# Folding a carried state's first decay into the lead's matmul sums, in a fused recurrence and FFN kernel on eight cores

## The chip, the cores and the metric

The kernel runs on the 8 cores of one Trainium2 chip, one launch, no traffic between cores. The time is the device time in microseconds of the slowest core. Each core has five engines with queues of their own: TensorE (PE), VectorE (DVE), ScalarE (ACT), GpSimd (POOL) and SyncE (SP, which here only issues DMAs). They meet through semaphores. SBUF and PSUM are the on-chip memories; PSUM has eight banks of 512 float32 per partition, and matmul results land there.

## The reference, cut to what matters

The input x is 4 sequences of 512 tokens with 128 features. The output is `x + s * g`, where both branches start from the layer norm of x:

```
xn = layernorm(x)
x_in, z = split(xn @ W_in)                     # 256 channels each
u  = silu(conv4(x_in) + conv_b)                # causal, 4 taps
B, C = split(u @ W_x)                          # 16 states each
dt = softplus(u @ W_dt + b_dt)
h_t = exp(-dt_t * exp(A_log)) * h_(t-1) + dt_t * u_t * B_t     # 256 channels x 16 states
s  = ((sum over states of h_t * C_t + u * D) * silu(z)) @ W_out
g  = silu(quant(gelu(quant(xn) @ quant(w_fc).T + b_fc)) @ quant(w_proj).T + b_proj)
```

`quant` rounds each block of 32 values to 3 mantissa bits below the power of two of the block's largest magnitude.

## The kernel before, in words

**Split.** Each core owns 256 tokens, half of a sequence. For the second half it also needs the state at the end of the first half. So every core works on two stretches of 256 tokens: the *lead* (the 256 tokens before its own; zeros for a first half) and its *own* tokens. Of the lead only the final state is wanted, and that needs no scan. For each state n it is a sum over lead tokens of `exp(-a_n * (sum of dt over later tokens)) * dt * u * B`, with a_n = exp(A_log). The sum of dt over later tokens is a triangular matmul into PSUM bank 0, called AFTER: L818 to L820 multiply `dts_lead` by `later` and `minus`, matrices of -1, so AFTER holds the negative sum.

**Lead, per state.** ACT makes `decay` = exp(AFTER * a_n) (L415, 16 of them, 512 elements each). DVE multiplies it by dt*u (called `weigh`, L630, two states alone and then seven pairs), and PE contracts it with B over the tokens (L843, `state`). After eight states ACT scales the result by `carry`, 0 or 1 (L422, `leave`), and PE turns it (L851, `turn_left`). DVE's `enter` (L650) multiplies this carried state by `first` = exp(-a_n * dt of the own stretch's first token), which ACT has made (L429). `carried` (L657) adds the result to the first token's input term in `dbu`, so that the scan can start from zero.

**Own tokens, per state.** POOL makes `dbu` = dt*u*B (two alone, then seven pairs, L347 and L353). ACT makes the decay factors in one of four PSUM banks (`own_decay`, L437). DVE scans (L664). Then the states split: states 0 to 3 are turned by PE and scaled by C on ACT; states 9, 14 and 15 are multiplied by C on DVE; the nine others on POOL (L367), behind its rounding of the FFN's hidden values (L358, L361). PE sums everything in PSUM (L891, L904, L955, L961), and DVE multiplies by silu(z) (L703, L708). PE applies W_out (L971, L976), and DVE applies the gate and the residual.

**B and C rows.** PE projects B to rows, DVE copies them to `b_rows` (L597), and SP then issues 16 DMAs that spread each row over all partitions. `c_rows` is copied on ACT and spread by 12 DMAs. POOL waits for B's in `dbu`.

**FFN beside it.** DVE finds block magnitudes in three steps, `largest`, `power`, `rounder` (L560, L554, L557): for w_fc into `wam`/`wmg`, for x into `xam`/`xmg`, both in SBUF, and for w_proj in a PSUM bank. POOL adds and subtracts the rounding constants for w_fc and x (L330 to L338), DVE for w_proj (L622, L624). PE turns the rounded w_fc and x (L807), and DVE copies both out of PSUM in the middle of the lead (L640, L641). ACT's Gelu writes `hid` in the middle of the scans, and DVE and POOL round it.

**The front.** Before the first real matmul PE multiplies a matrix of ones: 9 matmuls, then 8 small transposes that spread the conv taps and b_dt over the partitions (L726), then 7 more of ones (L722, `FILL = (9, 7)`). Then it turns xn of the lead (L746), projects it (L753) and convolves by matmuls (L758). The order on each engine is the order of the code; nothing is scheduled.

Of the kernel before, what the change touches and what calls it, by code (L numbers as in the profile page):

```python
# [8 lines left out]
ALU = mybir.AluOpType  # L9
# [20 lines left out]
FILL = (9, 7)  # L30
# [40 lines left out]
WP_ACT, LEFT_B_ACT, HQ_ACT = 5, 6, 14  # L71
C_ACT = {9: 0, 13: 1}
# [3 lines left out]
def build_program():  # L76
# [16 lines left out]
    with ctx:  # L93
        def sb(name, shape, dt=F32):
            return ctx.enter_context(nc.sbuf_tensor(name, shape, dt))

        def sem(name):
# [27 lines left out]
        minus = sb("minus", [P, P])  # L125
# [13 lines left out]
        wam = sb("wam", [P, HID // QB])  # L139
# [26 lines left out]
        first = sb("first", [P, NH, NS])  # L166
# [30 lines left out]
        s_xsum, s_diag_d = sem("s_xsum"), sem("s_diag_d")  # L197
# [4 lines left out]
        s_xmg, s_ones = sem("s_xmg"), sem("s_ones")  # L202
# [3 lines left out]
        s_weighed, s_lefts, s_carried, s_scan, s_hc = (  # L206
            sem("s_weighed"), sem("s_lefts"), sem("s_carried"), sem("s_scan"), sem("s_hc"))
# [5 lines left out]
        s_dts_lead, s_dts, s_aexp, s_first, s_zero = (  # L213
            sem("s_dts_lead"), sem("s_dts"), sem("s_aexp"), sem("s_first"), sem("s_zero"))
# [31 lines left out]
        lefts = [ps[:, bank, T:T + NS].rearrange("p (h n) -> p h n", h=NH) for bank in (1, 4)]  # L246
# [59 lines left out]
        def _(pool):  # L306
# [9 lines left out]
            pool.affine_select(out=later[:, :], in_=minus[:, :], compare_op=ALU.is_gt, fill=0.0, base=0,  # L316
# [5 lines left out]
            pool.wait_ge(s_xn, 2 * TB)  # L322
            for j in range(NH):
# [9 lines left out]
                               ALU.subtract).then_inc(s_wq[0], 1)  # L333
            pool.wait_ge(s_xn, 2 * TB)
# [36 lines left out]
        def _(act):  # L371
# [54 lines left out]
            act.wait_ge(s_aneg, 1)  # L426
# [45 lines left out]
            act.wait_ge(s_lefts, 1)  # L472
# [33 lines left out]
        def _(v):  # L506
# [101 lines left out]

            v.wait_ge(p_xcT, 1)
# [8 lines left out]


            linked()  # L620
            v.wait_ge(s_b_rows, 1)
            link(v.tensor_tensor(blocks(wpsum), blocks(wp[:, :]), spread(wpm[1]), ALU.add))  # L622
            linked()
            v.tensor_tensor(blocks(wq[:, 1, :]), blocks(wpsum), spread(wpmg[:, :]), ALU.subtract).then_inc(s_wq[1], 1)  # L624
# [12 lines left out]

            v.wait_ge(p_wqT, 1)
            v.wait_ge(p_xqT, 1)
            v.tensor_copy(wqT[:, 0, :], ps[:, FFN_T[0], :].bitcast(BF16)[:, 0:HID]).then_inc(s_wqT[0], 1)  # L640
            v.tensor_copy(flat(xqT[:, :, :]), ps[:, FFN_T[0], :].bitcast(BF16)[:, HID:HID + TB * P]).then_inc(s_xqT, 1)  # L641
# [11 lines left out]
            def carried(g, some):  # L653
                n = slice(g * GROUP + some.start, g * GROUP + some.stop)
                v.wait_ge(s_dbu, n.stop // 2 + 1)
                v.wait_ge(s_lefts, g + 1)
                v.tensor_tensor(dbu[:, n, :, 0], dbu[:, n, :, 0], lefts[g][:, :, some].rearrange("p h n -> p n h"),  # L657
                                ALU.add).then_inc(s_carried, 1)

            def scan(n):  # L660

                v.wait_ge(s_carried, 1 if n < GROUP // 2 else 2 if n < GROUP else 3)
# [11 lines left out]
            enter(0)  # L674
            carried(0, slice(0, GROUP // 2))
            for n in range(LAST):
                if n == GROUP // 2:
                    carried(0, slice(GROUP // 2, GROUP))
                if n == GROUP:
                    enter(1)  # L680
                    carried(1, slice(0, GROUP))
# [37 lines left out]
        def _(pe):  # L719
# [11 lines left out]
            fill(FILL[0], T)  # L731
# [9 lines left out]
            fill(FILL[1], T)  # L741
# [286 lines left out]
```

## Time and profile before

| | us |
|---|---|
| median of 2 runs (lowest, highest) | 62.37 (62.21, 62.53) |
| profiled execution, its own time | 61.87 |
| its span, slowest core (core 6) | 60.3 |
| spans of the eight cores | 59.1 to 60.3 |

| engine | busy us | share of the span |
|---|---|---|
| PE | 52.1 | 86% |
| DVE | 48.0 | 80% |
| ACT | 43.6 | 72% |
| POOL | 40.5 | 67% |

The span runs from the first to the last instruction of a core; the time has some 1.6 us around it. The chain that ended last gives PE 32%, ACT 29%, POOL 12%, DVE 4% and 16% to "issue". It passes from PE's front through ACT's decays to POOL's multiplications. No engine is the bound for the whole span, so what a change is worth has to be read stage by stage.

### The profile page before, as it was taken

The numbers are of one execution on the slowest core, as the hardware profiler recorded it, in microseconds if no ns is written. First come the engines' busy times: TensorE is split into PE (matmuls) and PEld (weight loads), VectorE is DVE, ScalarE is ACT, GpSimd is POOL, SyncE is SP. The second block draws the span as 40 slices with busy tenths as digits, with TensorE's granted clock in tenths as the row PEclk, the third lists the DMA queues.
The fourth block names the chain that finished last, engine by engine and source line by source line (L and its number), as shares of the span: only waits on it lengthen the run. The fifth ranks groups of instructions, "written<-read, shape, count | busy, mean of one in ns | idle before, by whom it ended". The sixth has DMA issues, their size and how long they took to land.

```text
span 60.3 us, 1194 instructions; the slowest of 8 cores (59.1 to 60.3 us)
## 1 busy us (share of the span) xinstructions
PE 52.1 (86%) x294; PEld 35.4 (59%) x294; DVE 48.0 (80%) x88; ACT 43.6 (72%) x81; POOL 40.5 (67%) x37
## 2 busy tenths in 40 slices
PE   0999959999999977999999949969999978879910
PEld 0668557888888932444474415345667858766900
DVE  1047638885889999999989988899898999997560
ACT  0910096639779999999999999999999899704000
POOL 2700005000799899999999999999999999980000
PEclk9999999999999999999999999999999999999999
DMA  0536978100004555555400555554000000000003
GB/s 0 135 111 178 194 209 277 50 0 0 5 0 146 203 182 179 183 184 181 145 10 16 191 174 173 169 169 152 0 11 0 0 0 0 0 5 0 0 0 87
DMA packets 5254, 5.61 MB, mean 93 GB/s; under 512 B 512, under 2 KB 4736, under 8 KB 5248
## 3 DMA queue, kind: packets, MB, share of 16 engines
q1 hardware_dynamic: 4960, 5.46, 29.5%
q10 hardware_dynamic: 288, 0.08, 0.6%
q8 instruction: 2, 0.03, 0.2%
q14 instruction: 4, 0.03, 0.2%
HBM read 1.74 MB, written 0.13 MB: 31 GB/s over the span
## 4 chain that ended last, share of the span: by engine, by line
PE 32%; ACT 29%; issue 16%; POOL 12%; DVE 4%; POOLq 3%; ACTq 0%; DVEq 0%
POOL hs L367 12%; ACT decay L415 11%; PE ps L722 6%; PE ps L758 6%; ACT ps L437 5%; PE ps L726 3%; PE ps L779 3%; PE ps L794 3%; POOLq L93 3%; ACT L476 2%; ACT L409 2%; DVE hs L664 2%; PE ps L753 2%; PE ps L955 2%; ACT hid L476 2%
## 5 line engine op out<-in xcount | busy, mean ns | idle before, releaser
L664 DVE TENSOR_TENSOR_SCAN hs<-ps,dbu 128x512 f32<-128x512 f32 x16 | 18.6, 1208 | 0.8 <-ACT ps L437 0.4
L353 POOL TENSOR_TENSOR dbu<-dtu,b_all 128x1024 f32<-128x1024 f32 x7 | 16.3, 2367 | 0.0
L843 PE MATMUL ps<-hs,lead_b 128*8 128x256 f32 x64 | 14.5, 379 | 0.7 <-DVE hs L630 0.7
L367 POOL TENSOR_TENSOR hs<-hs,c_all 128x512 f32<-128x512 f32 x9 | 11.1, 1271 | 0.0
L843 PEld LDWEIGHTS ps<-hs,lead_b 128*8 128x8 f32 x64 | 5.5, 89 | 8.8 <-issue 1.7
L437 ACT ACTIVATE ps<-dts,aneg 128x510 f32<-128x510 f32 x16 | 10.5, 673 | 0.0
L415 ACT ACTIVATE decay<-ps,aexp 128x512 f32<-128x512 f32 x16 | 9.4, 736 | 0.1
L630 DVE TENSOR_TENSOR hs<-decay,ps 128x1024 f32<-128x1024 f32 (+1 forms) x9 | 9.3, 1096 | 0.0
L891 PE MATMUL ps<-ident,hs 128*128 128x128 f32 x40 | 4.9, 274 | 0.4 <-POOL hs L367 0.4
L324 POOL TENSOR_TENSOR diag_d<-ident,cols_s 128x128 f32<-128x128 f32 x2 | 0.8, 400 | 6.6 <-DVE xn L538 6.6
L722 PE MATMUL ps<-warm 128*128 128x256 bf16 x16 | 3.8, 416 | 1.6 <-DVE warm L517 1.6
L891 PEld LDWEIGHTS ps<-ident,hs 128*128 128x128 f32 x40 | 4.3, 141 | 0.6 <-issue 0.6
L330 POOL TENSOR_TENSOR wsum<-wf_s,wmg 128x512 f32<-128x512 f32 x1 | 1.0, 1049 | 5.1 <-DVE wmg L557 5.1
L726 PE MATMUL ps<-ident,cols_s 128*128 128x128 f32 x18 | 3.7, 343 | 0.7 <-ACT hqT L491 0.7
L904 PE MATMUL ps<-scaled,ident 128*128 128x512 f32 x8 | 4.2, 602 | 0.0
L758 PE MATMUL ps<-xnT,wk 128*128 128x256 f32 x16 | 3.9, 378 | 0.0
L722 PEld LDWEIGHTS ps<-warm 128*128 128x128 bf16 x16 | 2.2, 144 | 2.4 <-issue 1.6
L726 PEld LDWEIGHTS ps<-ident,cols_s 128*128 128x128 f32 x18 | 2.7, 175 | 1.5 <-issue 1.3
L572 DVE SCALAR_TENSOR_TENSOR xc<-ps,cols_s,xc 128x256 f32<-128x256 f32 (+3 forms) x6 | 2.9, 482 | 0.6
L460 ACT ACTIVATE scaled<-ps,c_rows 128x256 f32<-128x256 f32 x8 | 3.3, 456 | 0.0
L758 PEld LDWEIGHTS ps<-xnT,wk 128*128 128x128 f32 x16 | 2.9, 189 | 0.4
L383 ACT ACTIVATE xnT<-ps 128x256 f32<-128x256 f32 x2 | 0.8, 384 | 3.3 <-PE ps L746 3.3
(130 smaller groups left out, 95.1 us busy)
## 6 DMA issues: line engine op xcount, KB each, us to landing
b_all<-b_rows SPq DMA_DIRECT2D x16, 128.0 KB
c_all<-c_rows SPq DMA_DIRECT2D x12, 128.0 KB
wd_s<-wd SPq DMA_DIRECT2D x1, 528.0 KB, 6.3
xt<-x_seq SPq DMA_DIRECT2D x2, 128.0 KB, 2.2
wf_s<-wf SPq DMA_DIRECT2D x1, 256.0 KB, 2.9
wp_s<-wp SPq DMA_DIRECT2D x1, 256.0 KB, 6.5
wz_s<-wz SPq DMA_DIRECT2D x1, 256.0 KB, 6.7
win_s<-w_in SPq DMA_DIRECT2D x1, 128.0 KB, 3.5
```

The costliest lines, as they stand in the source:

```text
L353: pool.tensor_tensor(dbu[:, n, :, :], dtu[:, :, :].unsqueeze(1).broadcast_to([P, 2, NH, T]), b_all[:, n, :].unsqueeze(2).broadcast_to([P, ...
L367: pool.tensor_tensor(hs[:, n, :, :], hs[:, n, :, :], c_all[:, n, :].unsqueeze(1).broadcast_to([P, NH, T]), ALU.mult).then_inc(s_hc_pool, 1)
L415: act.activation(decay[:, n % E_SLOTS, :], ps[:, AFTER, :], ACT.Exp, scale=aexp[:, n:n + 1]).then_inc(s_decay, 1)
L437: act.activation(halves(ps[:, bank, :])[:, :, 1:T], dts[:, :, 1:T], ACT.Exp, scale=aneg[:, n:n + 1]).then_inc(s_da, 1)
L630: v.tensor_tensor(weighed[:, n:n + count, :], decay[:, slot:slot + count, :], ps[:, DTU, :].unsqueeze(1).broadcast_to([P, count, TB * DI]) ...
L664: v.tensor_tensor_scan(flat(hs[:, n, :, :]), ps[:, DECAY_BANK[n % len(DECAY_BANK)], :], flat(dbu[:, n, :, :]), 0.0, ALU.mult, ALU.add).the ...
L722: pe.matmul(ps[:, CONV[1], 0:width], warm[:, 0:P], warm[:, 0:width], start=True, stop=True)
L726: return pe.matmul(dst, column.broadcast_to([P, P]), ident[:, :], is_transpose=True, start=start, stop=False, skip_group_check=True)
L758: mm = pe.matmul(ps[:, CONV[h], 0:T], wk[:, k, :], xnT[:, k + h * T:k + (h + 1) * T], start=(k == 0), stop=(k == TAPS - 1))
L843: mm = pe.matmul(ps[0:GROUP, STATE[g], 0:DI], lead_b[:, a, n * GROUP:(n + 1) * GROUP], weighed[:, n, a * DI:(a + 1) * DI], start=(n % GROU ...
L891: mm = pe.matmul(ps[:, Y_T, at:at + P], src[:, j, a * P:(a + 1) * P], ident[:, :], is_transpose=True, start=False, stop=last, skip_group_c ...
L904: pe.matmul(ps[:, Y_T, :], ident[:, :], scaled[:, i % 2, :], start=(i == 0), stop=False, skip_group_check=True).then_inc(p_yT, 1)
```

## The change

1. **The sums hold the own first step.** `minus` becomes `every`, a matrix of +1, and `later` is made from it, so AFTER is positive. Four more transposes add the own first token's dt to every row of AFTER. ACT's decays use `aneg` as their scale, so `aneg` is made before them. With that the carried state already has its first decay: `first` and `enter` are gone, `carried` reads the turned state in PSUM directly, and it is two instructions (eight states each) where it was three.
2. **Scratch in PSUM.** `wam` and `xam` move from SBUF to bank 0 (`wfm`, `xam`), before AFTER is written there. The AFTER matmuls so wait for `s_xmg`.
3. **w_proj's rounding sums on DVE** stand before dt*u and `lead_b`, no longer behind them.
4. **The FFN operands' copies** (`wqT`, `xqT`) move from DVE to ACT, behind decay 7.
5. **The second group of matmuls of ones** (7) is gone: `FILL = 9`.
6. **POOL's `diag_d`** no longer waits for xn. POOL still does both roundings of w_fc and x.

```diff
-FILL = (9, 7)
+FILL = 9
+FFN_ACT = 7
-        wam = sb("wam", [P, HID // QB])
-        xam = sb("xam", [P, TB * DM // QB])
+        wfm = ps[:, 0, 0:HID // QB]
+        xam = ps[:, 0, 2 * NS:2 * NS + TB * DM // QB]
...
-            pool.memset(minus[:, :], -1.0).then_inc(s_fill, 1)
+            pool.memset(every[:, :], 1.0).then_inc(s_fill, 1)
...
-            pool.wait_ge(s_xn, 2 * TB)
             for j in range(NH):
                 pool.tensor_tensor(diag_d[:, j, :], ident[:, :], d_skip[:, j:j + 1].broadcast_to([P, P]),
...
             act.activation(aexp[:, :], a_log, ACT.Exp).then_inc(s_aexp, 1)
             act.wait_ge(s_aexp, 1)
+            act.activation(aneg[:, :], aexp[:, :], ACT.Copy, scale=-1.0).then_inc(s_aneg, 1)
+            act.wait_ge(s_aneg, 1)
             act.wait_ge(p_after, 1)
...
-                               scale=aexp[:, n:n + 1]).then_inc(s_decay, 1)
-            act.activation(aneg[:, :], aexp[:, :], ACT.Copy, scale=-1.0).then_inc(s_aneg, 1)
+                               scale=aneg[:, n:n + 1]).then_inc(s_decay, 1)
+                if n == FFN_ACT:
+
+                    act.wait_ge(p_wqT, 1)
+                    act.wait_ge(p_xqT, 1)
+                    act.activation(wqT[:, 0, :], ps[:, FFN_T[0], :].bitcast(BF16)[:, 0:HID], ACT.Copy).then_inc(s_wqT[0], 1)
+                    act.activation(flat(xqT[:, :, :]), ps[:, FFN_T[0], :].bitcast(BF16)[:, HID:HID + TB * P],
+                                   ACT.Copy).then_inc(s_xqT, 1)
...
-            for j in range(NH):
-                act.activation(first[:, j, :], aneg[:, :], ACT.Exp, scale=dts[:, j, 0:1]).then_inc(s_first, 1)
...
-            def enter(g):
+            def carried(g):
 
                 n = slice(g * GROUP, (g + 1) * GROUP)
+                v.wait_ge(s_dbu, n.stop // 2 + 1)
                 v.wait_ge(p_left, g + 1)
-                v.wait_ge(s_first, NH)
-                v.tensor_tensor(lefts[g], ps[:, LEFT[g], 0:NH * GROUP].rearrange("p (h n) -> p h n", h=NH),
-                                first[:, :, n], ALU.mult).then_inc(s_lefts, 1)
...
+                v.tensor_tensor(dbu[:, n, :, 0], dbu[:, n, :, 0],
+                                ps[:, LEFT[g], 0:NH * GROUP].rearrange("p (h n) -> p n h", h=NH),
                                 ALU.add).then_inc(s_carried, 1)
...
-            fill(FILL[0], T)
+            fill(FILL, T)
...
-            fill(FILL[1], T)
...
+            pe.wait_ge(s_xmg, 1)
+            pe.matmul(ps[:, AFTER, 0:DI], later[:, :], dts_lead[:, 0, :], start=True, stop=False, skip_group_check=True)
+            pe.matmul(ps[:, AFTER, 0:DI], every[:, :], dts_lead[:, 1, :], start=False, stop=False, skip_group_check=True)
+            pe.matmul(ps[:, AFTER, DI:2 * DI], later[:, :], dts_lead[:, 1, :], start=False, stop=False, skip_group_check=True)
+            pe.wait_ge(s_dts, NH)
+            for a in range(TB):
+                for j in range(NH):
+                    at = a * DI + j * P
+                    mm = spread_column(ps[:, AFTER, at:at + P], dts[:, j, 0:1], False)
+            mm.then_inc(p_after, 1)
```

On PE, the front and the lead's sums, before (`warm` is the matrix of ones):

```order
L722 MATMUL ps<-warm 128x256 x9
L726 MATMUL ps<-ident,cols_s 128x128 x8
L722 MATMUL ps<-warm 128x256 x7
L746 MATMUL ps<-ident,xn 128x128 x2
L753 MATMUL ps<-xnT,win_s 128x256
```

and now:

```order
L711 MATMUL ps<-warm 128x256 x9
L715 MATMUL ps<-ident,cols_s 128x128 x8
L734 MATMUL ps<-ident,xn 128x128 x2
L741 MATMUL ps<-xnT,win_s 128x256
L746 MATMUL ps<-xnT,wk 128x256 x2
```

The turning of xn follows the small transposes directly.

On ACT, the lead, before (`left` is the carried state, `dts` dt of the own tokens):

```order
L409 ACTIVATE aexp<-cols_s 128x16
L415 ACTIVATE decay<-ps,aexp 128x512 x16
L417 ACTIVATE aneg<-aexp 128x16
L422 ACTIVATE left<-ps,cols_s 8x256
L429 ACTIVATE first<-aneg,dts 128x16 x2
L434 ACTIVATE ps<-ident 128x2
L437 ACTIVATE ps<-dts,aneg 128x2x255
```

and now:

```order
L408 ACTIVATE aexp<-cols_s 128x16
L410 ACTIVATE aneg<-aexp 128x16
L416 ACTIVATE decay<-ps,aneg 128x512 x8
L422 ACTIVATE wqT<-ps 128x512
L423 ACTIVATE xqT<-ps 128x256
L416 ACTIVATE decay<-ps,aneg 128x512 x8
L429 ACTIVATE left<-ps,cols_s 8x256
L438 ACTIVATE ps<-ident 128x2
L441 ACTIVATE ps<-dts,aneg 128x2x255
```

`aneg` has moved ahead of the decays, the two copies stand between them, and `first` is gone.

On DVE, from B's rows to the scans, before:

```order
L611 TENSOR_TENSOR ps<-ps,dts_lead 128x512
L615 COPY lead_b<-ps 128x2x8 x2
L622 TENSOR_TENSOR ps<-wp_s,ps 128x512
L624 TENSOR_TENSOR wq<-ps,wpmg 128x512
L630 TENSOR_TENSOR hs<-decay,ps 128x512 x2
L640 COPY wqT<-ps 128x512
L641 COPY xqT<-ps 128x256
L630 TENSOR_TENSOR hs<-decay,ps 128x1024 x7
L650 TENSOR_TENSOR ps<-ps,first 128x16
L657 TENSOR_TENSOR dbu<-dbu,ps 128x8
L664 SCALAR_TENSOR_TENSOR hs<-ps,dbu 128x512 x4
```

and now:

```order
L616 TENSOR_TENSOR ps<-wp_s,ps 128x512
L618 TENSOR_TENSOR wq<-ps,wpmg 128x512
L623 TENSOR_TENSOR ps<-ps,dts_lead 128x512
L627 COPY lead_b<-ps 128x2x8 x2
L635 TENSOR_TENSOR hs<-decay,ps 128x512 x2
L635 TENSOR_TENSOR hs<-decay,ps 128x1024 x7
L650 TENSOR_TENSOR dbu<-dbu,ps 128x16
L658 SCALAR_TENSOR_TENSOR hs<-ps,dbu 128x512 x4
```

DVE's row of weighings is no longer broken by copies, and one small instruction stands between it and the scans.

## Rows read from the trace of the kernel before

**Rows 1.** Spans of the cores: fastest and slowest.
```profile
core 4: 59.1 us, clock 1.000
...
core 6: 60.3 us, clock 1.000
```

**Rows 2.** Timeline of PE, core 6, the front: start, duration, operation, count, [idle before].
```profile
5.40 1.70 PE L722 MATMUL ps<-warm 128*128 128x256 bf16 x7
6.90 0.63 PE L746 MATMUL ps<-ident,xn 128*128 128x128 f32 x2
8.16 0.67 PE L753 MATMUL ps<-xnT,win_s 128*128 128x256 f32 x2 [0.62 <-ACT xnT L383]
...
10.61 0.60 PE L753 MATMUL ps<-xnT,win_s 128*128 128x259 f32 x2
```

**Rows 3.** Timeline of PE on core 4 (first row) and core 1 (second).
```profile
5.97 0.38 PE L746 MATMUL ps<-ident,xn 128*128 128x128 f32 x2
...
4.08 1.71 PE L726 MATMUL ps<-ident,cols_s 128*128 128x128 f32 x8 [0.40 <-DMA cols_s<-cols]
```

**Rows 4.** Timeline of DVE, core 6: normalised x, then block magnitudes and B's rows.
```profile
5.10 0.60 DVE L538 TENSOR_SCALAR xn<-xt,mv,rstd 128x128 f32<-128x128 f32 x2
...
14.27 0.18 DVE L554 TENSOR_SCALAR wam<-wam 128x16 int32<-128x16 int32 x1
14.96 0.17 DVE L557 TENSOR_SCALAR wmg<-wam 128x16 f32<-128x16 f32 x1 [0.52 <-DVE wam L554]
...
15.60 0.76 DVE L554 TENSOR_SCALAR xam<-xam 128x8 int32<-128x8 int32 x1
16.46 0.17 DVE L557 TENSOR_SCALAR xmg<-xam 128x8 f32<-128x8 f32 x1
16.57 0.42 DVE L597 COPY b_rows<-ps 128x256 f32<-128x256 f32 x1
...
17.97 0.18 DVE L554 TENSOR_SCALAR ps<-ps 128x16 int32<-128x16 int32 x1
18.26 0.18 DVE L557 TENSOR_SCALAR ps<-ps 128x16 f32<-128x16 f32 x1
```

**Rows 5.** Timeline of ACT, core 6: the lead, then a copy and what follows it.
```profile
19.25 0.22 ACT L409 ACTIVATE aexp<-cols_s 128x16 f32<-128x16 f32 x1
19.61 9.37 ACT L415 ACTIVATE decay<-ps,aexp 128x512 f32<-128x512 f32 x16
...
39.07 0.59 ACT L488 ACTIVATE wqT<-ps 128x512 bf16<-128x512 bf16 x1
39.55 0.70 ACT L437 ACTIVATE ps<-dts,aneg 128x510 f32<-128x510 f32 x1
```

**Rows 6.** Timeline of DVE, core 6: end of the lead, scans, hidden magnitudes, the tail.
```profile
22.37 8.00 DVE L630 TENSOR_TENSOR hs<-decay,ps 128x1024 f32<-128x1024 f32 x7
...
30.95 4.57 DVE L664 TENSOR_TENSOR_SCAN hs<-ps,dbu 128x512 f32<-128x512 f32 x4 [0.17 <-DVE dbu L657]
...
37.44 0.19 DVE L557 TENSOR_SCALAR hmg<-ps 128x32 f32<-128x32 f32 x1
...
47.51 4.56 DVE L664 TENSOR_TENSOR_SCAN hs<-ps,dbu 128x512 f32<-128x512 f32 x4
...
54.70 0.75 DVE L703 TENSOR_TENSOR hs<-hs,ps 128x256 f32<-128x256 f32 x2
55.83 0.75 DVE L708 TENSOR_TENSOR yg<-sz,ps 128x256 f32<-128x256 f32 x2 [0.38 <-PE ps L961]
```

**Rows 7.** Timeline of POOL, core 6.
```profile
15.28 1.05 POOL L330 TENSOR_TENSOR wsum<-wf_s,wmg 128x512 f32<-128x512 f32 x1 [5.13 <-DVE wmg L557]
...
18.83 1.27 POOL L343 TENSOR_TENSOR dtu<-dts,xc 128x512 f32<-128x512 f32 x1
...
38.98 1.93 POOL L358 TENSOR_TENSOR hsum<-hid,hmg 128x1024 f32<-128x1024 f32 x1
...
42.93 11.11 POOL L367 TENSOR_TENSOR hs<-hs,c_all 128x512 f32<-128x512 f32 x9
```

More of the change, by code:

```diff
@@ L124, in build_program @@
         warm = sb("warm", [P, T], BF16)
-        minus = sb("minus", [P, P])
+        every = sb("every", [P, P])
         later = sb("later", [P, P])
@@ L312, in _ @@
             pool.tensor_copy(identb[:, :], ident[:, :]).then_inc(s_identb, 1)
-            pool.memset(minus[:, :], -1.0).then_inc(s_fill, 1)
+            pool.memset(every[:, :], 1.0).then_inc(s_fill, 1)
             pool.memset(lead_b[:, :, :], 0.0).then_inc(s_fill, 1)
             pool.wait_ge(s_fill, 2)
-            pool.affine_select(out=later[:, :], in_=minus[:, :], compare_op=ALU.is_gt, fill=0.0, base=0,
+            pool.affine_select(out=later[:, :], in_=every[:, :], compare_op=ALU.is_gt, fill=0.0, base=0,
                                pattern=[[-1, P]], channel_multiplier=1).then_inc(s_later, 1)
@@ L583, in _ @@
             v.wait_ge(ld_wf, 16)
-            link(largest(wam[:, :], wf[:, :]))
+            v.wait_ge(s_xnT, 2)
+            link(largest(wfm, wf[:, :]))
             linked()
-            link(power(wam[:, :]))
+            link(power(wfm))
             linked()
-            rounder(wam[:, :], wmg[:, :]).then_inc(s_wmg, 1)
+            rounder(wfm, wmg[:, :]).then_inc(s_wmg, 1)
             v.wait_ge(s_xn, 2 * TB)
-            link(largest(xam[:, :], own_xn))
+            link(largest(xam, own_xn))
             linked()
-            link(power(xam[:, :]))
+            link(power(xam))
             linked()
-            rounder(xam[:, :], xmg[:, :]).then_inc(s_xmg, 1)
+            rounder(xam, xmg[:, :]).then_inc(s_xmg, 1)
             v.wait_ge(p_b, 1)
@@ L606, in _ @@
             link(rounder(wpm[0], wpmg[:, :]))
+            linked()
+            v.wait_ge(s_b_rows, 1)
+            link(v.tensor_tensor(blocks(wpsum), blocks(wp[:, :]), spread(wpm[1]), ALU.add))
+            linked()
+            v.tensor_tensor(blocks(wq[:, 1, :]), blocks(wpsum), spread(wpmg[:, :]), ALU.subtract).then_inc(s_wq[1], 1)
             v.wait_ge(p_xcT, 1)
@@ L617, in _ @@
             lead.then_inc(s_lead_b, 1)
[L620 to L624, printed above, removed]
             def weigh(n, count):
@@ L636, in _ @@
             weigh(1, 1)
[L638 to L641, printed above, removed]
             for n in range(2, NS, 2):
                 weigh(n, 2)
[L645 removed]
+            def carried(g):
                 n = slice(g * GROUP, (g + 1) * GROUP)
+                v.wait_ge(s_dbu, n.stop // 2 + 1)
                 v.wait_ge(p_left, g + 1)
[L649 to L657 removed]
+                v.tensor_tensor(dbu[:, n, :, 0], dbu[:, n, :, 0],
+                                ps[:, LEFT[g], 0:NH * GROUP].rearrange("p (h n) -> p n h", h=NH),
                                 ALU.add).then_inc(s_carried, 1)
             def scan(n):
[L662 removed]
+                v.wait_ge(s_carried, n // GROUP + 1)
                 v.wait_ge(s_da, n + 1)
@@ L672, in weigh_out @@
                                 ALU.mult).then_inc(s_hc, 1)
-            enter(0)
-            carried(0, slice(0, GROUP // 2))
             for n in range(LAST):
[L677 to L681, printed above, removed]
+                if n % GROUP == 0:
+                    carried(n // GROUP)
                 scan(n)
@@ L817, in _ @@
             pe.wait_ge(s_xnT, 2)
-            pe.matmul(ps[:, AFTER, 0:DI], later[:, :], dts_lead[:, 0, :], start=True, stop=False)
-            pe.matmul(ps[:, AFTER, 0:DI], minus[:, :], dts_lead[:, 1, :], start=False, stop=True)
-            pe.matmul(ps[:, AFTER, DI:2 * DI], later[:, :], dts_lead[:, 1, :], start=True, stop=True).then_inc(p_after, 1)
+            pe.wait_ge(s_xmg, 1)
[8 more added lines that the diff above has]
+            mm.then_inc(p_after, 1)
             pe.wait_ge(s_identb, 1)
```

22 lines of the change are left out of this document (9 added, 13 removed).

## The prediction

> **What bounds the kernel now.** I read the cores' spans first. They differ by 1.2 us, from 59.1 us on core 4 to 60.3 us on core 6 [rows 1]. Then I read PE's timeline on both. Core 6 begins to turn the lead's xn at 6.90 us [rows 2], core 4 at 5.97 us [rows 3]. That 0.93 us is most of the difference, so the front is on the path one for one, and the slowest core is the one whose matmuls of ones last longest.
>
> Their length is set by PE's clock. The seven on core 6 go from 5.40 to 6.90, 0.214 us for 256 columns: the lower level, 1.2 GHz. Its two transposes of xn take 0.63, against 0.38 on core 4 [rows 2, 3]. So core 6 is still at 1.2 GHz when they end at 7.53. The projection at 8.16 runs at 2.4 GHz: 0.67 for two passes of 256 columns. Each core rises at a moment of its own. The granted clock of the whole run reads 1.000 [rows 1] and does not show this; the pace does. xn itself is ready at 5.10 + 0.60 = 5.70 [rows 4], so PE comes 1.2 us late.
>
> From there, ACT sets the pace of the lead: 16 decays without a gap, 19.61 to 28.98, 0.586 each [rows 5]. DVE follows closely, its last weighing ending at 30.37, and the scans begin at 30.95 [rows 6]. POOL works without idle time from 18.83 to 54.04 [rows 7]. It ends the chain that ended last. Behind it come the last scan, its products, and `yg` at 55.83 [rows 6].
>
> **The front (no second fill).** The last of the small transposes starts before 5.40, where the second fill begins [rows 2], so PE can turn xn at about 5.76, 0.06 after xn is ready. From there to the projection took 8.16 - 6.90 = 1.26 us [rows 2], so the projection starts at 7.02: a gain of 1.14. On core 6 the clock rose between 7.53 and 8.16. If it does so again, at the midpoint 7.85, the projection and some of what follows run 0.83 us at half pace, which loses 0.41. Net -0.73; with the rise at either end it is -0.89 to -0.57. I take **-0.75**. Nothing else holds it up: w_in has landed and `wk` is made by 7.2 in the timeline, and `wk` is wanted at 7.9.
>
> **Scratch in PSUM.** From `power` to `rounder` DVE took 14.96 - 14.27 = 0.69 and 16.46 - 15.60 = 0.86 in SBUF, but 18.26 - 17.97 = 0.29 for w_proj in PSUM [rows 4]. So 0.40 + 0.57 = 0.97 would go. B's rows, copied at 16.57, could be copied at 15.60, or as soon as PE has them (about 15.7): 0.87 earlier. POOL's first rounding comes 0.40 earlier and its row moves with it, so `dtu` starts 0.40 sooner [rows 7]. The Trainium skill, "SBUF — State Buffer", section "Who interferes with whom", says that such a one-source VectorE operation can take the port pair that GpSimd uses, and that the later of the two then waits for the other's whole instruction. The trace bears it out for `xam`: it ends at 16.36, with POOL's L330 at 16.33 [rows 4, 7]. By that rule alone only the 0.57 would go, since POOL was idle at 14.27; the 0.40 is the same pause without a partner. Without the 0.40, POOL's -0.40 becomes 0, which changes no end below.
>
> **ACT in the lead.** `aexp` to the first decay took 0.36 [rows 5]; `aneg` now repeats that step, **+0.36**. PE's four new transposes cost some 0.46 (half of a transpose's 0.214 us, at the high clock, and a little for each), and AFTER, complete at 18.9 before, is so at about 19.4, before ACT is ready at 19.97: hidden. The new waits of those matmuls, for `xmg` and for dt, are met by then. Behind decay 7 come two copies. One of 512 took 39.55 - 39.07 = 0.48 in ACT's row [rows 5]; half as wide lies between 0.24 and 0.48, I take 0.32: **+0.80**. Decay 15 so ends at 28.98 + 1.16 = 30.14 in the old clock of the trace (front's gain left out, as in all that follows here).
>
> **DVE, lead to scans.** w_proj's rounding moves ahead of dt*u and only swaps places. DVE loses 0.6 us of copies, but that buys nothing, since it now waits for ACT: the last pair is weighed from 30.25 to 31.4, **+1.03**. `enter` and one small wait, 0.29, are gone. The first scan starts at 31.7 against 30.95, **+0.75**. `first` no longer stands before own_decay 0, but own_decay 1 needs the bank that the weighings read, so ACT goes on at 31.5, +0.86 against its old place. Everything behind it on ACT (C's rows, own decays, Gelu) moves by **+0.86**, and DVE's scans from the fifth on with it. `carried` now needs five of POOL's products instead of three; the fifth is made four pairs before 38.98 - 0.40 (2.33 each, seven in 16.3 by the page), at 29.3, so it is covered by 2 us [rows 7].
>
> **POOL.** It is 0.40 ahead. Its rounding of `hid` may start at 38.58, and the magnitudes come at 37.44 + 0.19 + 0.86 = 38.5 [rows 6]: just in time. Its nine products then end at 53.65, against 54.04. The scan that the last of them needs (state 13, the third of the four from 47.51) ends at 47.51 + 3.42 + 0.86 = 51.8, and the product starts at 52.4, so they don't wait.
>
> **The tail.** The rest stands behind DVE: state 14's product, the product for silu(z), scan 15, and its products, to 54.70 + 0.75 + 0.86 = 56.3. Then comes `yg`. Before, `yg` waited for PE until 55.83, which left DVE 0.38 idle [rows 6]; now it starts when DVE is free, at about 56.25, +0.4. PE still has the last scan's four matmuls before `yg`'s, which takes half of it. End: **+0.19**, with the whole +0.86 as the upper bound and POOL's -0.40 as the lower.
>
> **Sum.** -0.75 + 0.19 = -0.56 us on the profiled execution's 61.87 (span 60.3): 61.3. That execution stood 0.50 below the median of the runs shown, 62.37, so the forecast is 62.37 - 0.56 = **61.8 us**. Its bounds: -0.89 - 0.40 = -1.3 (61.1) and -0.57 + 0.86 = +0.3 (62.7). `diag_d` is free: POOL has nothing else to do until 15.28 [rows 7], and the DVE work that it now lies beside is statistics of x.
>
> **Rivals.** *1. The clock rises later.* Taking out 1.5 us of dense work leaves PE idle for some 0.15 us before xn and 0.6 us before the projection, on every core. If the rise needs what the fill gave, a core that would have risen near 7 to 8 us does the projection, the lead's convolutions and the second turning at 1.2 GHz. Before, this work lay from 8.16 to 10.61, 2.45 us at the high clock [rows 2]. At half pace it takes up to 4.9, from 7.02 to 11.9, which is 1.3 us later than before; risen at 9.5, it ends 0.1 later. I price it at +0.8, with the tail +1.0: 63.4 us. It decides as soon as one core of eight rises later than about 8.9 us (7.02 + 2.45 + half of 1.9 = 10.4, and +0.19 gives 10.6). The Trainium skill, "TensorE: Matmul & The Clock Gate", Part 1, calls the low level the default, released by sustained activity that a free-running monitor judges. By it this rival is what happens. For it speaks that no core in the trace rose before several microseconds of dense work, and core 6 not by 7.53. Against it: core 1 stood idle 0.40 us for its constants [rows 3] and still rose before core 6 did.
>
> *2. The lead's price is paid in full.* If the tail has no slack for DVE's and ACT's +0.86, the end is -0.75 + 0.86 = +0.1: 62.5 us. For it: DVE, ACT and POOL end within 1.5 us of each other. Against it: the 0.38 us in which DVE waited before `yg`.
>
> *3. The ACT copies cost nothing,* because DVE's lag is what counted: then +0.36 alone lies on the lead, the tail moves by POOL's -0.40, and the end is -1.15: 61.2 us. Against it: DVE ended its weighings 1.4 us after ACT's last decay, hardly more than the 1.14 of one pair [rows 5, 6]; it was not behind.
>
> **Numbers.** Forecast 0.49, rival 1 0.33, rival 2 0.11, rival 3 0.07. The likeliest case gives 61.8. On its own its range is 61.1 to 62.7. The range from 61.2 to 63.6 leaves out its lowest end and the worst of rival 1. 2% is 1.25 us, about what a measurement of this kernel can tell from no change: faster by more needs a time under 61.1 (rival 3 and the low end of the forecast, 0.11), slower by more a time over 63.6 (the upper third of rival 1, 0.13), and 0.76 stays between.
>
> **What would show it.** Front: L734 starts near 5.8 on every core; the second projection (L741, before at 10.61) near 9.9 on the slowest core if right, at 11 or later if rival 1 holds, with two transposes of xn then spread 0.43 apart. Scratch: L558 to L561 0.29 apart three times. Lead: first decay 0.36 further from `aexp`; from first to last decay 10.2; DVE idle before weighings; first scan 0.75 later relative to the front. Tail: no idle time before `yg`, POOL's last product done before state 14's. It fails if PE's clock stays low past 9 us on any core, or if the DVE row in the tail turns out to be delayed by something other than ACT's +0.86.

## The result and the profile after

The changed kernel took **64.87 us** (median of 11 executions, 63.70 to 65.11). The kernel before, on the same chip, took 62.16 us (10 executions, 61.75 to 62.53). The ratio given is **1.028, 95% interval 1.023 to 1.033**: slower. Ratios with an interval, here and below, leave out executions over 1.5% above the kernel's fastest or with one die over 1% behind the other; here those are the seven with the latest cores, and with them the medians give 64.87 / 62.16 = 1.044. The profiled execution took 63.7 us.

The spans of the cores, changed kernel:

```profile
core 0: 60.0 us, clock 1.000
...
core 4: 60.3 us, clock 1.000
core 5: 62.1 us, clock 1.000
```

Seven cores lie between 60.0 and 60.3, and core 5 is 2 us behind them. Before, the cores spread from 59.1 to 60.3 [rows 1]. Over 12 executions of the changed kernel, 54 of 96 core spans are between 59.8 and 60.4, none lies between 60.4 and 61.6, and 42 are from 61.6 to 63.6. No execution was without a late core. So the time has two losses: every core in time takes about 0.9 us more than the best did before, though its front should have been shorter, and the slowest core ends at 62.1 to 63.6, a further 1.9 us or more behind. The page of the changed kernel gives hints of both (first row: busy us, share and count of instructions; then the chain that ended last, by engine; then one group: busy us, mean ns):

```profile
PE 53.4 (86%) x291; PEld 36.0 (58%) x291; DVE 46.9 (75%) x83; ACT 43.8 (70%) x81; POOL 40.5 (65%) x37
...
ACT 32%; PE 24%; DVE 19%; issue 16%; DMA 3%; ACTq 1%; DVEq 0%
...
L746 PE MATMUL ps<-xnT,wk 128*128 128x256 f32 x16 | 5.3, 478 | 0.0
```

PE has three instructions fewer and is busy 1.3 us longer. The chain goes through DVE (19%, before 4%) instead of POOL (12% before, now none): POOL no longer ends it. And the 16 convolution matmuls take 478 ns each, against 378 before: 16 x 0.1 = 1.6 us, on the slowest core.

**The front.** Timeline of PE on core 5, the late one (start, duration, operation, count, [idle before <- what ended it]):

```profile
5.75 0.66 PE L734 MATMUL ps<-ident,xn 128*128 128x128 f32 x2 [0.26 <-DVE xn L542]
7.04 1.19 PE L741 MATMUL ps<-xnT,win_s 128*128 128x256 f32 x2 [0.62 <-ACT xnT L382]
8.03 1.91 PE L746 MATMUL ps<-xnT,wk 128*128 128x256 f32 x4
9.73 0.63 PE L734 MATMUL ps<-ident,xn 128*128 128x128 f32 x2
10.16 1.51 PE L746 MATMUL ps<-xnT,wk 128*128 128x256 f32 x4
11.51 0.60 PE L741 MATMUL ps<-xnT,win_s 128*128 128x259 f32 x2
```

and on core 0, in the same execution:

```profile
5.78 0.41 PE L734 MATMUL ps<-ident,xn 128*128 128x128 f32 x2 [0.27 <-DVE xn L542]
6.82 0.67 PE L741 MATMUL ps<-xnT,win_s 128*128 128x256 f32 x2 [0.62 <-ACT xnT L382]
7.33 1.02 PE L746 MATMUL ps<-xnT,wk 128*128 128x256 f32 x4
...
9.27 0.60 PE L741 MATMUL ps<-xnT,win_s 128*128 128x259 f32 x2
```

Both turn xn at the same moment, 5.75 and 5.78. On core 0 the two passes of the projection take 0.67 us and four convolutions 1.02: 2.4 GHz. On core 5 they take 1.19 and 1.91: 1.2 GHz. The second group of convolutions (1.51) is where it rises, some way between 10.16 and 11.51. The second projection starts at 11.51 against 9.27, and the 2.24 us are still there at the end (62.1 against 60.0). The granted clock of both cores reads 1.000; only the paces show it. What PE did before is the same on both: it was idle for 0.26 us before the turning and 0.62 before the projection. The turning itself tells them apart already: 0.41 us against 0.66. On all seven cores in time it took 0.41 to 0.59, so there the clock was up before it ended, at 6.2 to 6.5. The Trainium skill, "TensorE: Matmul & The Clock Gate", Part 1, says that the array is throttled by default, that activity releases the throttle, and that the monitor runs free and does not start over with a kernel. The trace fits this: the same instructions at the same times found the clock up on core 0 in the turning and on core 5 only after 10.16.

**The lead and the tail.** To see them without the front, I compare core 0 above with core 4 of before, whose projection starts at 6.98. So 0.16 us has to be added to each difference. ACT, changed kernel, core 0:

```profile
17.91 0.21 ACT L408 ACTIVATE aexp<-cols_s 128x16 f32<-128x16 f32 x1
18.22 0.22 ACT L410 ACTIVATE aneg<-aexp 128x16 f32<-128x16 f32 x1
18.58 4.74 ACT L416 ACTIVATE decay<-ps,aneg 128x512 f32<-128x512 f32 x8
23.16 0.65 ACT L422 ACTIVATE wqT<-ps 128x512 bf16<-128x512 bf16 x1
23.63 0.44 ACT L423 ACTIVATE xqT<-ps 128x256 bf16<-128x256 bf16 x1
23.90 4.81 ACT L416 ACTIVATE decay<-ps,aneg 128x512 f32<-128x512 f32 x8
...
34.12 1.08 ACT L480 ACTIVATE hid<-ps 128x512 f32<-128x512 f32 x2
```

DVE there, magnitudes, weighings, first scans and the end:

```profile
12.94 0.18 DVE L558 TENSOR_SCALAR ps<-ps 128x16 int32<-128x16 int32 x1
13.46 0.17 DVE L561 TENSOR_SCALAR wmg<-ps 128x16 f32<-128x16 f32 x1 [0.34 <-DVE ps L558]
...
14.10 0.17 DVE L558 TENSOR_SCALAR ps<-ps 128x8 int32<-128x8 int32 x1
14.38 0.17 DVE L561 TENSOR_SCALAR xmg<-ps 128x8 f32<-128x8 f32 x1
...
25.34 4.69 DVE L635 TENSOR_TENSOR hs<-decay,ps 128x1024 f32<-128x1024 f32 x4 [0.70 <-ACT decay L416]
...
30.29 1.22 DVE L658 TENSOR_TENSOR_SCAN hs<-ps,dbu 128x512 f32<-128x512 f32 x1 [0.17 <-DVE dbu L650]
...
54.88 0.74 DVE L697 TENSOR_TENSOR yg<-sz,ps 128x256 f32<-128x256 f32 x2
57.05 0.48 DVE L702 TENSOR_TENSOR prod<-gate,ps 128x128 f32<-128x128 f32 x2 [1.43 <-PE ps L970]
```

The end of before's core 4, of which no row was shown:

```profile
53.52 0.75 DVE L703 TENSOR_TENSOR hs<-hs,ps 128x256 f32<-128x256 f32 x2
54.65 0.75 DVE L708 TENSOR_TENSOR yg<-sz,ps 128x256 f32<-128x256 f32 x2 [0.38 <-PE ps L961]
56.23 0.51 DVE L713 TENSOR_TENSOR prod<-gate,ps 128x128 f32<-128x128 f32 x2 [0.83 <-PE ps L976]
```

and PE's last two groups, before (core 4), then changed (core 0):

```profile
54.38 1.06 PE L971 MATMUL ps<-wz_s,hs 128*128 128x128 f32 x8
55.27 1.08 PE L976 MATMUL ps<-wz_s,yg 128*128 128x128 f32 x8
```

```profile
54.78 1.13 PE L965 MATMUL ps<-wz_s,hs 128*128 128x128 f32 x8 [0.16 <-DVE hs L692]
55.74 1.06 PE L970 MATMUL ps<-wz_s,yg 128*128 128x128 f32 x8
```

The differences, with the 0.16 added, against what the steps gave:

| point | before, core 4 | changed, core 0 | later by | predicted |
|---|---|---|---|---|
| first decay | 18.43 | 18.58 | 0.31 | 0.36 |
| end of the decays | 27.78 | 28.71 | 1.09 | 1.16 |
| end of the weighings | 29.18 | 30.03 | 1.01 | 1.03 |
| first scan | 29.76 | 30.29 | 0.69 | 0.75 |
| `hid` (Gelu) | 33.42 | 34.12 | 0.86 | 0.86 |
| POOL's nine products | 41.75 | 41.40 | -0.19 | -0.40 |
| `yg` | 54.65 | 54.88 | 0.39 | 0.4 |
| `prod` | 56.23 | 57.05 | **0.98** | 0.19 |

All but POOL's row, half as far ahead as taken, came as worked out down to `yg`. The last step did not: `prod` is 0.98 later, and that is the end of the kernel. PE's `yg` matmuls account for 0.63 (55.74 - 55.27 + 0.16), since they stand behind the ones that wait for L692. The other 0.35 is a stretch in which nothing runs. From the start of PE's last group to `prod` it was 56.23 - 55.27 = 0.96 us before and is 57.05 - 55.74 = 1.31 now, with the same eight matmuls between.

### The profile page after: what moved, and what is told of

The parts are those of the page before. It is cut to its first block, busy times and chain, and to the rows that moved or that the text cites. A ratio compares the mean times of both kernels' runs of the same rounds, so it can differ in the third digit from the quotient of the medians.

```text
span 62.1 us, 1178 instructions; the slowest of 8 cores (60.0 to 62.1 us)
## 1 busy us (share of the span) xinstructions
PE 53.4 (86%) x291; PEld 36.0 (58%) x291; DVE 46.9 (75%) x83; ACT 43.8 (70%) x81; POOL 40.5 (65%) x37
## 4 chain that ended last, share of the span: by engine, by line
ACT 32%; PE 24%; DVE 19%; issue 16%; DMA 3%; ACTq 1%; DVEq 0%
PE ps L746 8%; ACT ps L441 8%; ACT decay L416 8%; DVE hs L635 7%; DVE hs L658 6%; ACT scaled L464 5%; DMA xt<-x_seq 3%; PE ps L767 3%; PE ps L782 3%; PE ps L741 3%; ACT L480 2%; ACT L408 2%; PE ps L965 2%; PE ps L734 2%; ACT hid L480 2%
## 5 line engine op out<-in xcount | busy, mean ns | idle before, releaser
L416 ACT ACTIVATE decay<-ps,aneg 128x512 f32<-128x512 f32 x16 | 9.5, 746 | 0.1
L746 PE MATMUL ps<-xnT,wk 128*128 128x256 f32 x16 | 5.3, 478 | 0.0
L886 PE MATMUL ps<-ident,hs 128*128 128x128 f32 x40 | 4.9, 274 | 0.0
L746 PEld LDWEIGHTS ps<-xnT,wk 128*128 128x128 f32 x16 | 4.0, 258 | 0.8
L886 PEld LDWEIGHTS ps<-ident,hs 128*128 128x128 f32 x40 | 4.3, 141 | 0.2 <-issue 0.2
L711 PE MATMUL ps<-warm 128*128 128x256 bf16 x9 | 2.1, 412 | 1.6 <-DVE warm L521 1.6
L871 PEld LDWEIGHTS ps<-ident,hs 128*128 128x128 f32 x16 | 1.8, 141 | 2.0 <-issue 2.0
L871 PE MATMUL ps<-ident,hs 128*128 128x128 f32 x16 | 2.4, 275 | 0.5 <-ACT wqT L492 0.5
```

The source lines that it names most:

```text
L746: mm = pe.matmul(ps[:, CONV[h], 0:T], wk[:, k, :], xnT[:, k + h * T:k + (h + 1) * T], start=(k == 0), stop=(k == TAPS - 1))
L871: mm = pe.transpose(ps[:, TURNED_BANK[i % 2], at:at + P], hs[:, n, j, a * P:(a + 1) * P], ident[:, :])
L886: mm = pe.matmul(ps[:, Y_T, at:at + P], src[:, j, a * P:(a + 1) * P], ident[:, :], is_transpose=True, start=False, stop=last, skip_group_c ...
```

## The experiments

Two theories stood for the late cores. One is rival 1's: taking the second fill out left idle stretches before the turning and the projection, and a core whose clock has not risen by then rises much later. The other: the fill is innocent, and the changed lead or something outside the kernel (a transfer, a disturbed die) makes them. For the lead, the question was which of its parts costs, and for the tail, what the 0.35 us are.

### 1. The second fill back

```
-FILL = 9
+FILL = (9, 7)
...
+            fill(FILL[1], T)
```

> The changed kernel with the second group of seven matmuls of ones put back, nothing else. Theory T (without that group the clock of TensorE rises late on some cores, and the lead's edits cost about 1.0 us by themselves, since between the first projection and the end the changed kernel's undisturbed cores take 1.0 us more than before): no core rises after 8.2 us, spans 60.1 to 61.4, time 63.1 us. Rival R1 (all of the loss is the clock, the lead is neutral): 62.2 us. Rival R2 (the group has nothing to do with it): 64.9 us plus up to 1 us of fill.

Measured: 63.0 us (62.73 to 63.21, 4 executions), before on the same chip 62.31; ratio 1.016 (1.011 to 1.021). In the profiled execution the cores end between 60.1 and 61.5 with no gap among them. On core 0 the turning is later and the clock is up when it begins:

```profile
6.56 0.38 PE L735 MATMUL ps<-ident,xn 128*128 128x128 f32 x2
7.57 0.67 PE L742 MATMUL ps<-xnT,win_s 128*128 128x256 f32 x2 [0.62 <-ACT xnT L382]
```

The fill costs 0.75 us of front on this core and saves 1.9 us of the kernel by the medians (64.87 to 63.0), 1.2% by the ratios. What is left, 1.6%, is the rest of the change.

### 2. The kernel before without its second fill

```
-FILL = (9, 7)
+FILL = (9, 0)
```

> The kernel before with the second group of seven matmuls of ones taken out, nothing else. Theory T: the same late rise on some cores as in the changed kernel, without the lead's cost, about 63.9 us; the cores that rise in time are at 59.0 to 59.3, the late ones at 61 to 62.5. Rival R2 (the clock rises when it will, the change's other edits delay it): every core starts its first turning near 5.8 and the time is 61.2 us.

Measured: 64.18, 61.13, 63.93 and 64.35 us. Before took 62.31 on that chip, so this one line, alone, slows the kernel before by 1.6 to 2.0 us in three executions of four. Of its 32 core spans 12 are late (60.9 to 62.8). In the profiled one the spans are 59.0 to 59.2 us on five cores and 61.1, 61.3 and 62.6 on three. The projection on its core 5, then on core 1:

```profile
7.65 1.19 PE L753 MATMUL ps<-xnT,win_s 128*128 128x256 f32 x2 [0.62 <-ACT xnT L383]
```

```profile
7.06 0.67 PE L753 MATMUL ps<-xnT,win_s 128*128 128x256 f32 x2 [0.62 <-ACT xnT L383]
```

The same two paces as in the changed kernel, with nothing of the lead changed in this one. So the late cores are the fill's, and the theory that the lead or something else makes them falls. Its one execution without a late core took 61.13 us, which is what the edit was worth where the clock was up in time.

Core 5 is the latest of the three, and its trace shows a still later rise:

```profile
4.16 1.94 PE L726 MATMUL ps<-ident,cols_s 128*128 128x128 f32 x8 [0.48 <-DMA cols_s<-cols]
...
12.48 1.07 PE L753 MATMUL ps<-xnT,win_s 128*128 128x259 f32 x2
```

Its constants landed late, so that PE was idle for 0.48 us once more, and the second projection is still at 1.2 GHz at 12.48. On the other two late cores it starts at 11.45 and 11.61 and takes 0.60.

### 3. The FFN copies back on VectorE as well

```
-                if n == FFN_ACT:
-                    act.activation(wqT[:, 0, :], ...)
...
+            v.tensor_copy(wqT[:, 0, :], ...)
```

This is experiment 1 with that, behind the second weighing.

> As the first of these, and the two copies of the FFN operands are back on VectorE between the second and the third weighing. If the two copies on ScalarE (0.80 us in its row) are what the lead costs, the time is 0.8 us under the first one: 62.3 us. If the cost is elsewhere in the lead (negated exponents first, sums), no gain: 63.1 us, or worse by VectorE's 0.6 us.

Measured: 62.45 us (62.09 to 62.63, 10 executions); ratio 1.004 (1.001 to 1.008). Against experiment 1 the copies on ScalarE cost 0.55 us by the medians, 1.2% by the ratios. The tail on core 0 differs too:

```profile
55.81 0.75 DVE L695 TENSOR_TENSOR yg<-sz,ps 128x256 f32<-128x256 f32 x2 [0.38 <-issue]
57.39 0.51 DVE L700 TENSOR_TENSOR prod<-gate,ps 128x128 f32<-128x128 f32 x2 [0.83 <-PE ps L969]
```

`prod` waits 0.83 as before, and now `yg` stands idle for 0.38 with nothing awaited ("issue").

### 4. Ones in the gap, in the kernel before

```
-FILL = (9, 7)
+FILL = (9, 1)
...
             turn_x(0)
+            fill(3, T)
```

Instead of delaying xn, the matmuls of ones stand where PE is idle: one ahead of the turning and three between it and the projection.

> The kernel before with the second group cut from seven to one, and three matmuls of ones put behind the first turning of xn, where TensorE waits for ScalarE's copy. Theory T, in the form that it is work in TensorE's idle stretch that counts and not the delay: rises as before, by 8.2 us, first turning near 5.8, time 62.16 - 0.9 = 61.3 us. Rival (so little is not enough): late rises, 63 to 64 us.

Measured: 61.66 us (61.13 to 62.85, 10 executions); ratio 0.992 (0.988 to 0.996). In seven executions no core is late (highest span 60.4), in three one is (60.9, 61.1 and 61.3): 3 of 80 cores instead of 44%, but not cured, and a little slower than expected.

### 5. Two tiny instructions on VectorE, ahead of the magnitudes of w_proj

```
+            for i in range(2):
+                v.memset(spare[:, i:i + 1], 0.0)
```

This is experiment 1 with two memsets of one column whose result nobody reads.

> The changed kernel with the seven matmuls of ones put back, as in the first experiment, and two memsets of one column on VectorE at a place where it waits anyway. In the first experiment's trace the first product of the tail starts 1.43 us after yg has ended, and 0.22 to 0.3 us after TensorE's last matmul; before it was 0.83 and about 0.1. Theory S (the 0.35 us are VectorE's own, from where its instructions lie in its program, which is five instructions shorter): the wait becomes about 1.1 us and the time 62.65 us. Rival (it belongs to the order of work, yg directly behind the last scan's products): 1.43 us again and 63.0 us.

Measured: 62.73 us (62.70 to 62.85, 4 executions); ratio 1.011 (1.009 to 1.014), against 1.016 (1.011 to 1.021) without them. That is 0.5% or some 0.3 us faster, but the intervals overlap, so it is the trace that decides. The end on core 0, DVE and then PE:

```profile
56.59 0.74 DVE L700 TENSOR_TENSOR yg<-sz,ps 128x256 f32<-128x256 f32 x2
58.40 0.51 DVE L705 TENSOR_TENSOR prod<-gate,ps 128x128 f32<-128x128 f32 x2 [1.06 <-PE ps L974]
```

```profile
57.45 1.06 PE L974 MATMUL ps<-wz_s,yg 128*128 128x128 f32 x8
```

From PE's last group to `prod` it is 0.95 us again, as before. The wait before `prod` is 1.06 on all eight cores here and 1.43 on all eight of experiment 1. The memsets change no data and no wait of the tail. So the 0.35 us are a pause of DVE's own, and whether it falls there depends on what stands ahead of it in DVE's program, which is what theory S of the expectation says.

### 6. One more fill at either place

```
-FILL = (9, 7)
+FILL = (10, 1)
...
             turn_x(0)
+            fill(4, T)
```

> The kernel before with the front's matmuls of ones as 10 before the small transposes, 1 behind them and 4 behind the first turning of xn (the fourth experiment had 9, 1 and 3). Theory: three of ten executions of the fourth experiment had one late core because TensorE still idled; with the holes filled more fully none has, time 61.4 us. Rival (the fourth matmul delays the projection where the clock is low, or the late cores have another cause): 61.6 us or more.

Measured: 61.23 us (61.08 to 61.54, 6 executions), before 62.11 on that chip; ratio 0.988 (0.985 to 0.991). No span of its 48 is over 60.0 us. PE on core 0:

```profile
5.39 0.42 PE L722 MATMUL ps<-warm 128*128 128x256 bf16 x1
5.72 0.66 PE L746 MATMUL ps<-ident,xn 128*128 128x128 f32 x2
6.18 0.90 PE L722 MATMUL ps<-warm 128*128 128x256 bf16 x4
7.01 0.67 PE L753 MATMUL ps<-xnT,win_s 128*128 128x256 f32 x2
```

The turning starts at 5.72 as in the changed kernel, no idle stretch is left on this core, and the projection runs at 2.4 GHz from 7.01 on. The fill thus keeps the whole gain of the front, and the late cores are gone.

### 7. Experiment 6 with the scratch in PSUM alone

```
+        wfm = ps[:, 0, 0:HID // QB]
+        xam = ps[:, 0, 2 * NS:2 * NS + TB * DM // QB]
```

with the two waits that the bank then needs.

> The sixth kernel (before, holes filled) and in addition only the change's second part: the magnitudes of w_fc and x are made in PSUM. The changed kernel's trace shows 0.52 and 0.28 us where SBUF took 0.69 and 0.86, and GpSimd's row 0.19 us sooner. GpSimd's last product is what the tail waits for before. Theory: 0.19 us under the sixth, 61.2 us. Rival (VectorE ends as late): equal.

Measured: **61.06 us** (60.92 to 61.22, 5 executions); ratio 0.984 (0.982 to 0.986), so 0.4% below experiment 6, with intervals that overlap a little. It is the fastest of all kernels run here. `power` to `rounder` takes 0.53 for the first pair and 0.28 for the second, as in the changed kernel. So this part of the change seems to pay by itself, by 0.2 us or so (61.23 - 61.06).

### 8. Experiment 3 with the holes filled

> The third kernel (change, copies of the FFN operands on VectorE) with the front's holes filled as in the sixth. Theory: the front gives 0.9 us against the third: 61.5 us, equal to the sixth within 0.3. Rival (folding the first step in pays once the copies are away): under 61.2 us.

```
-FILL = (9, 7)
+FILL = (10, 1)
```

(and `fill(4, T)` behind the first turning, as in 6.) Measured: 61.40 us (61.19 to 61.80, 6 executions); ratio 0.990 (0.987 to 0.993). It holds all of the change but the copies and the fill, and is 0.6% slower than experiment 7, which holds the scratch alone. So nothing is seen to be gained by the first step folded into the lead's sums, `aneg` ahead of the decays and the rest. The first scan of core 0 starts at 29.79, 22.79 us behind the projection; in experiment 7 at 29.99, also 22.79 behind. `prod` then starts 49.42 us behind the projection (56.42) against 49.18 (56.38). Of `yg`'s stretch ahead of it, 0.38 us is again idle with nothing awaited, as in experiment 3, and in experiment 7 it is not. So the 0.6% may be that pause more than the edits.

### 9. The changed kernel with the holes filled

Its edit is that of experiment 8, on the changed kernel.

> The changed kernel as it is, with the front's idle stretches filled by matmuls of ones (10 before the small transposes, 1 behind, 4 behind the first turning). Its first turning starts as early as in the changed kernel. Theory (late rises of the clock are the changed kernel's loss in the front, and they come from idle stretches): no late core, spans 60.0 to 60.5, time 62.1 us, 2.7 us under the changed kernel. Rival (TensorE must be held back until the clock is up): 63 us or more.

Measured: 63.10 us (62.86 to 64.39, 8 executions), before 62.91 on that chip; ratio 0.999 (0.994 to 1.004). This chip granted a clock of 0.95 on one die and 0.98 on the other to this kernel, and both kernels are slower on it, so only the ratio counts: at 62.1 to 62.3 for before, as on the other chips, it would be 62.0 to 62.2 us, an estimate. Two small edits of the fill so turn +2.8% into no difference. Against experiment 8, which has the copies back on DVE, it is 0.9% slower, by ratios that come from two chips.

One execution took 64.39, with core 7 at 62.8 and the others at 60.5 to 61.6. Its front:

```profile
6.69 0.66 PE L735 MATMUL ps<-ident,xn 128*128 128x128 f32 x2
...
8.00 1.17 PE L742 MATMUL ps<-xnT,win_s 128*128 128x256 f32 x2
```

That core came to its xn 0.7 to 0.9 us behind four of the others and was still at 1.2 GHz at 8.00. Being late alone doesn't explain it: core 2 began its turning at 6.59, only 0.1 ahead, and its projection ran at 2.4 GHz. So filled holes are no guarantee. Before, too, one core was that late now and then (spans of 64.4 and 64.0 in two of 46 executions).

### 10. The copies on ScalarE alone, in the kernel before

```
                 if n == 7:
+                    act.activation(wqT[:, 0, :], ...)
+                    act.activation(flat(xqT[:, :, :]), ...)
...
-            v.tensor_copy(wqT[:, 0, :], ...)
```

> The kernel before with only the change's fourth part: the two FFN copies on ScalarE behind decay 7. Theory (ScalarE's row is the lead's path, VectorE's 0.6 us of copies there ran beside it): ScalarE's decays end 0.8 us later, the first scan starts about 0.7 later, and since VectorE had 0.38 us to spare in the tail the end moves by 0.3 to 0.8, and 0.4 more if the late start of the tail's first product comes with it: 62.5 to 63.3 us. Rival (VectorE's row was the path, the move is free or pays): 62.2 us or less.

Measured: 62.97 us (62.67 to 63.35, 10 executions), before 62.91; ratio 1.008 (1.002 to 1.015), some 0.5 us. The medians of all executions differ by 0.1% only, so the time of this run is weak evidence. ACT and DVE on core 0:

```profile
23.09 0.65 ACT L420 ACTIVATE wqT<-ps 128x512 bf16<-128x512 bf16 x1
23.57 0.44 ACT L421 ACTIVATE xqT<-ps 128x256 bf16<-128x256 bf16 x1
23.83 4.80 ACT L415 ACTIVATE decay<-ps,aexp 128x512 f32<-128x512 f32 x8
```

```profile
57.23 0.51 DVE L715 TENSOR_TENSOR prod<-gate,ps 128x128 f32<-128x128 f32 x2 [1.06 <-PE ps L978]
```

The two copies take 0.48 and 0.26 us of ACT's row (23.09 to 23.57 to 23.83), 0.74 together. The wait before `prod` is 1.06, without the pause. Firmer than this run's ratio is experiment 5 against 3: the copies on ScalarE and no pause seen in the tail, 1.011 (1.009 to 1.014), against the copies on VectorE, 1.004 (1.001 to 1.008). So the copies cost some 0.7% without the pause, by ratios from two chips, and the 1.2% between experiments 1 and 3 has room for both.

## Why the prediction was wrong

The forecast was 61.8 us, and its range ended at 63.6. The time was above it, on the side of rival 1.

**The front: the step that failed.** "If it does so again, at the midpoint 7.85" took the clock's rise as a moment given from outside, to which the work moves closer. The turning did start where it was put (5.78 against 5.76), and on cores in time the projection even came earlier (6.82 against 7.02). But the rise did not stay. On core 5 it came after 10.16, and 44% of the core spans lie in the late group: two idle stretches now stood where the fill's 1.5 us had kept PE busy. Experiment 2 shows the loss with this line alone, experiment 1 shows it gone with the line back, and experiment 6 shows that the turning need not be delayed: it turns xn as early as the changed kernel, with matmuls in the idle stretches, and has no late core. Which of the stretches counts, and by what rule, was not shown. Where the clock was up in time, the earlier turning was worth 0.9 to 1.2 us (experiment 6's 61.23 against 62.11, experiment 2's one execution of 61.13 against 62.31), more than the 0.75 taken.

**Rival 1** named the mechanism, and the price of its front was near: +0.8 was taken, and the second projection of the slowest core came at 11.51, 0.90 later than the 10.61 of before. With the tail's measured 0.98 that is 1.88, and the profiled execution is 63.7 - 61.87 = 1.83 us longer. So of its +1.0 the tail's +0.19 was the short term. Two things lay beyond it. In seven of the twelve executions one core ended at 63.3 to 63.6, another 1.2 to 1.5 us later than core 5 here; none of these was profiled. Core 5 of experiment 2 is such a case, 1.3 to 1.5 us behind the other late cores there, and it rose only after 12.48, beyond the whole stretch that the rival priced, which ended at 11.9; that theirs did the same is likely, not shown. And its chance, 0.33, was too small. Of the cores 44% were late, and a kernel that waits for the slowest of eight almost never escapes: if the cores were independent, 0.56 to the eighth power, 1% of the executions, would. The prediction spoke of "a core that would have risen near 7 to 8 us" and did not carry the share of such cores to the slowest of eight. The trace of before had that share: on cores 0, 2, 3 and 6 the seven fills took 1.46 to 1.70 us, where they take 0.93 at 2.4 GHz, so on four of eight the clock rose only from about 6.5 on (an estimate from these durations), when on the cores in time above it was already up (6.2 to 6.5). What it held against this rival, that core 1 had been idle for 0.40 and still rose first [rows 3], was one core, idle earlier.

**The lead was right** to 0.07 us at each point of the table, and so was the step that ACT sets its pace: rival 3, in which the copies cost nothing, falls with experiment 3 against 1 and against 5. The copy of 256 columns took 0.26 to 0.27 where 0.32 was taken.

**Scratch in PSUM** was half right. The second pair fell from 0.86 to 0.28, as taken. The first fell from 0.69 to 0.52, not to 0.29, so 0.17 of the 0.40 went, and POOL came 0.19 earlier instead of 0.40 (17.31 for `dtu` on core 0). The Trainium skill, "SBUF — State Buffer", section "Who interferes with whom", has only the port pair that VectorE shares with GpSimd cause contention. By that rule only the pair beside GpSimd would go, and that is nearly what was measured. What the first pair waits for, with nothing on GpSimd and its scratch in PSUM, stays open; the last section has what comes with it. B's rows were copied 0.74 earlier (14.49 against 15.39, with the 0.16), 0.87 was taken.

**The tail: the second step that failed.** +0.19 was taken and +0.98 measured. "PE still has the last scan's four matmuls before `yg`'s, which takes half of it" was wrong: those matmuls need L692, which is 0.85 later, so they moved with it by 0.56 and `yg`'s behind them by 0.63. The slack of 0.38 that I saw before `yg` on DVE was 0.22 on PE (0.85 - 0.63). The upper bound, +0.86, covered this 0.63. The remaining 0.35, the pause before `prod`, no row of before could show. So for the tail rival 2 ("the lead's price is paid in full"), which had 0.11, was the nearer one.

**Put together**, in the ratios to before: filling the holes instead of delaying the turning, -1.2% (6); scratch in PSUM, -0.4% (7); the first step folded in and what goes with it, +0.6% with the pause before `yg` (8 against 7); the copies on ScalarE, with the pause, +0.9% (9 against 8). Together that is no difference, 0.999, which is so by construction, as each step is taken from the one before it; the last step goes from one chip to another. The late cores make the 2.8% of the result out of it, or 4.4% by the medians of all executions.

## What to carry to other kernels

Matmuls that compute nothing are part of the schedule: before one takes them out, one looks at what idle stretches they leave on PE while the clock is still at 1.2 GHz, and moves them into those stretches rather than dropping them. A risk that hits a share of the cores has to be carried to the slowest of eight before it is given a chance. And slack that one engine shows before an instruction is worth something only if the engine that feeds the next one isn't held by the same late producer.

## What the runs showed of the hardware

- **Two groups of cores and nothing between**: 59.8 to 60.4 and 61.6 to 63.6 us for one program. In the profiled execution the one core of the upper group is the one whose PE clock rose late, and in that of experiment 2 the three late cores are. The whole run's granted clock read 1.000 for both; the pace of the first projection (0.67 or 1.19 us) tells them apart.
- **A pause of DVE's own**, about 0.36 us, that awaits nothing and moves with what stands ahead of it in the program. With 83 instructions it stood before `prod` (waits of 1.42 to 1.43 on all eight cores, in the changed kernel and in experiments 1 and 9). With the two copies back on DVE it stood before `yg` (0.38, "issue", on core 0 in 3 and 8), two instructions earlier. With two memsets, which make 85 instructions too, it was not to be seen at either place, so their count alone doesn't set it.
- **A packet of instructions comes with it.** In the DMA records the last packet of an instruction queue (q14) starts 0.6 to 0.9 us after the start of the paused instruction, on every core: on core 0 at 57.72 against `prod`'s 57.05 in the changed kernel, at 56.48 against `yg`'s 55.81 in experiment 3 and at 55.51 against 54.84 in 8. In experiment 5 it starts at 57.55, within the wait before `prod`. Its first packet goes with the first pair's pause in the same way, 0.6 to 0.9 us after the start of `wmg` (14.06 against 13.46). So both pauses may be DVE waiting for its instructions; that the loading makes them was not shown.
- **The first int32-to-float pair of the lead on DVE** keeps a pause of 0.34 us in PSUM (0.51 to 0.52 in SBUF), the later two have none there.
- **One chip ran at a granted clock of 0.95 to 0.98** where the others had 0.99 to 1.00, and the kernel before took 62.91 us on it instead of 62.1 to 62.3.
